# Graph layers: small operations divided anew over VectorE, ScalarE and GpSimd, with a new order of work

## The chip, the cores and the metric

One core of a Trainium2 chip. A core has TensorE (PE in the profile, PEld for its weight loads), VectorE (DVE), ScalarE (ACT), GpSimd (POOL) and SyncE (SP, here only issuing transfers). Each runs its own instructions in the order of its queue and waits for the others on semaphores. The metric is the time of one execution on the device, in microseconds, median of the runs.

## What is computed

32 graphs of 256 nodes with 256 features. With H the pattern of nonzero entries of `adj`, per graph (`g`):

```python
# layer 0: hypergraph convolution twice, a norm between, then residual and norm
w  = adj[g, 0]                        # first row: weights of the hyperedges
Dn = 1 / (H @ w)     (0 where the sum is 0)
Be = 1 / H.sum(0)    (0 where the sum is 0)
S  = H @ diag(Be) @ H.T
h  = relu(Dn * (S @ x @ W1.T) + b1)
h  = layer_norm(h) * gamma + beta
y  = Dn * (S @ h @ W2.T) + b2 + x
x1 = layer_norm(x + y)
# layer 1: graph convolution with self loops, A = max(H, I)
dinv = 1 / sqrt(A.sum(1))
a  = dinv * (A @ (dinv * x1)) @ W + b
out = layer_norm(x1 + tanh(a))
```

A norm is (x - mean) / sqrt(var + 1e-5).

## The kernel before

Everything is float32. A product of two float32 matrices is made of float32r parts: a value is split into `hi` (rounded) and `lo` (what is left), and three of the four part products are summed in PSUM. So almost every product has three helpers: ScalarE copies PSUM to `hi`, VectorE or GpSimd subtracts for `lo`, and TensorE goes on when `lo` is there.

TensorE's stages for one graph, 96 instructions in all, by the letters that the text uses: **S** = H diag(Be) H.T (8 matmuls of 258 columns), **U** = x.T S (12 of 256), **R1, R0** = U.T W1.T for the two halves of the nodes (6 each of 512), **V** = 8 transposes of the relu output `v` of 128x128, **W** = v G with G made of gamma and W2 (24 of 256), **Y** = S hw (12), **Z** = xd A (8), **A** = z W (12).

Software pipelining: a queue has slots t = -4 to 35, and in slot t each stage works on graph t plus its own offset. Slots in the middle run in a loop unrolled four times (`run_slots`, line 44). A slot of every engine is a list written by hand: the order in it is the order of the queue. TensorE's slot (line 676) is R1, R0 of graph t-1, Z of t-3, Y of t-2, V of t-1, A of t-3, U of t, W of t-1, S of t+1. Setup work (transposing W1 and G, splitting the weights) is placed in single slots at the start.

Names that the change and the text touch:

- `Hb` (L547, DVE): adj != 0 as bfloat16. SyncE transposes it by DMA into `HTb` (for the first three graphs TensorE does); ScalarE copies that to `HT` and sums it into `cnt` (L399).
- `Be` from `cnt` (L336 to L340, POOL: add TINY, power -1, copy to `Behi`), `Belo` and `HBlo` (L279, L283, POOL), `HBhi` (L419, ACT).
- `sc_in`, `sc_mask` (L503 to L505, DVE), `sc` = powers -1 and -0.5 (L303, POOL), `Dn` (L311, POOL).
- `Shi` (L373, ACT), `Slo` (L606, DVE); `uhi` (L425), `ulo` (L565); `z` (L601, L613, DVE) = Dn * R + b1; `v` = relu (L381, L390, ACT); `vhi` (L405, L409, ACT), `vlo` (L517, L525, DVE).
- Norm of v: bn_stats (L537, L625), bn_aggr (L553), then on POOL add eps (L297) and power -0.5 (L299). `hw` (L580, DVE), `hwhi` (L369, ACT), `hwlo` (L315, POOL).
- `xb` = 2x + b2 (L540, DVE). `y` (L496, DVE); its norm: bn_stats (L511), bn_aggr (L533), on POOL add eps, negate the mean, power, product (L288 to L293), then `x1` (L439, ACT).
- `xdhi` = x1 * dinv (L364, ACT), `xdlo` (L593, DVE: x1 * dinv - xdhi); `zhi` (L385, ACT), `zlo` (L489, DVE); `a_pre` (L572, DVE); `th` = tanh (L377, ACT); `res` (L323, POOL); norm as before (L559, L620, L327 to L332), `out_t` (L432, ACT).

Of the kernel before, what the change touches and what calls it, by code (L numbers as in the profile page):

```python
# [807 lines left out]
```

## Time and profile before

| | |
|---|---|
| median of 3 runs | 450.92 us (448.85 to 452.01) |
| the profiled execution | 450.27 us, of which the span from first to last instruction is 448.5 us |
| PE, PEld busy | 417.6 us (93%), 397.9 us (89%) |
| DVE busy | 406.4 us (91%) |
| ACT busy | 329.5 us (73%) |
| POOL busy | 376.6 us (84%) |
| granted TensorE clock, mean | 0.983 |
| chain that ended last | PE 91%, DVE 3%, POOL 2%, ACT 1%, issue 1%, DMA 1% |

A busy share alone says little here: five queues are more than 70% busy, and one of them sets the pace. The chain of work that ended last tells which; the table of stretches tells whether that holds from the first to the last slot.

### The profile page before, as it was taken

To read this page: it belongs to the slowest core of one execution; us is meant where nothing else is said; L and a number is where in the kernel's file an instruction comes from. 1 tells how busy PE (TensorE), PEld (TensorE's weight loads), DVE (VectorE), ACT (ScalarE), POOL (GpSimd) and SP (SyncE) were. 2 spreads that over 40 slices of the span, in tenths; PEclk is the share of its full clock that TensorE was granted. 3 is DMA by queue.
4 is the path that set the end of the run, shared out by engine and by line. 5 is a ranking of instruction groups with operands and counts; after the bars stand their busy time and mean duration, and the time that the engine had idled before them with its cause. 6 is when DMAs were issued, how large, how long until landed. Compare 5 with 4: busy or idle time off the path is not lost.

```text
span 448.5 us, 9650 instructions
## 1 busy us (share of the span) xinstructions
PE 417.6 (93%) x3104; PEld 397.9 (89%) x3104; DVE 406.4 (91%) x1072; ACT 329.5 (73%) x709; POOL 376.6 (84%) x719
## 2 busy tenths in 40 slices
PE   2889999999999999999999999999999999999741
PEld 2778999999999999999999999999999999999731
DVE  0978999999999999999999999999999999999751
ACT  3466777877788787877887788777887778776542
POOL 5547878998999999998999999999999999896543
PEclk9899999999999999999999999999999999999986
DMA  7812312333222223333222233323222232100002
GB/s 221 212 35 58 43 47 59 84 84 83 69 56 74 53 82 82 82 82 82 59 58 64 65 82 82 82 82 75 53 67 59 75 84 60 37 25 24 25 23 70
DMA packets 62168, 31.84 MB, mean 71 GB/s; under 512 B 35776, under 2 KB 61504, under 8 KB 62144
## 3 DMA queue, kind: packets, MB, share of 16 engines
q1 hardware_dynamic: 62144, 31.54, 28.0%
q8 instruction: 12, 0.20, 0.2%
q14 instruction: 12, 0.10, 0.1%
HBM read 19.33 MB, written 8.39 MB: 62 GB/s over the span
## 4 chain that ended last, share of the span: by engine, by line
PE 91%; DVE 3%; POOL 2%; ACT 1%; issue 1%; DMA 1%; ACTq 0%; POOLq 0%
PE ps L636 84%; PE ps L726 3%; PE ps L733 3%; DMA adj_t<-in_adj_dram 1%; DVE y L496 1%; DVE bn_y L511 0%; DVE vlo L525 0%; PE ps L651 0%; DVE xdlo L593 0%; POOL rs_o L330 0%; POOL res L323 0%; ACT x L439 0%; PE ps L718 0%; POOL HBlo L283 0%; ACT W1hi L348 0%
## 5 line engine op out<-in xcount | busy, mean ns | idle before, releaser
L315 POOL TENSOR_TENSOR hwlo<-hw,hwhi 128x512 fp32r<-128x512 f32 x32 | 48.2, 1505 | 15.0 <-ACT hwhi L369 15.0
L323 POOL TENSOR_TENSOR res<-x,th 128x512 f32<-128x512 f32 x32 | 41.6, 1300 | 8.4 <-ACT th L377 8.4
L439 ACT ACTIVATE x<-y,nb_y,rs_y 128x256 f32<-128x256 f32 x64 | 35.0, 594 | 15.5 <-POOL nb_y L293 15.5
L319 POOL TENSOR_TENSOR xlo<-x_t,xhi 128x512 fp32r<-128x512 f32 x32 | 42.3, 1322 | 0.0
L636 PE MATMUL ps<-Ghi,vhi 128*128 128x256 f32 x256 | 40.7, 281 | 1.7 <-DVE vlo L525 1.7
L636 PE MATMUL ps<-Ghi,vlo 128*128 128x256 f32 x256 | 40.8, 282 | 0.0
L636 PE MATMUL ps<-Glo,vhi 128*128 128x256 f32 x256 | 40.8, 282 | 0.0
L636 PE MATMUL ps<-W1hi,uhi 128*128 128x512 f32 x128 | 40.5, 398 | 0.0
L636 PE MATMUL ps<-W1lo,uhi 128*128 128x512 f32 x128 | 39.9, 393 | 0.0
L636 PE MATMUL ps<-W1hi,ulo 128*128 128x512 f32 x128 | 39.8, 392 | 0.0
L432 ACT ACTIVATE out_t<-res,nb_o,rs_o 128x256 f32<-128x256 f32 x64 | 35.0, 597 | 4.6 <-POOL nb_o L332 4.5
L385 ACT CAST zhi<-ps 128x512 fp32r<-128x512 f32 x32 | 18.8, 588 | 26.0 <-PE ps L636 25.7
L636 PEld LDWEIGHTS ps<-Ghi,vhi 128*128 128x128 f32 x256 | 34.7, 189 | 2.3 <-DVE vlo L525 1.5
L283 POOL TENSOR_TENSOR HBlo<-HT,Belo 128x512 fp32r<-128x512 f32 x32 | 33.6, 1051 | 2.5
L593 DVE SCALAR_TENSOR_TENSOR xdlo<-x,sc,xdhi 128x256 fp32r<-128x256 f32 x64 | 33.2, 559 | 2.0 <-ACT xdhi L364 2.0
L636 PEld LDWEIGHTS ps<-Glo,vhi 128*128 128x128 f32 x256 | 34.9, 188 | 0.0
L381 ACT ACTIVATE v<-z 128x512 f32<-128x512 f32 x32 | 20.3, 633 | 19.7 <-DVE z L601 19.7
L636 PEld LDWEIGHTS ps<-Ghi,vlo 128*128 128x128 f32 x256 | 34.8, 188 | 0.0
L419 ACT ACTIVATE HBhi<-HT,Behi 128x256 fp32r<-128x256 f32 x64 | 29.1, 504 | 6.9 <-POOL Behi L340 6.9
L636 PE MATMUL ps<-HBhi,HT 128*128 128x258 f32 x128 | 27.1, 294 | 6.3 <-POOL HBlo L283 4.2
L425 ACT CAST uhi<-ps 128x512 fp32r<-128x512 f32 x32 | 18.8, 586 | 19.0 <-PE ps L636 19.0
L636 PE MATMUL ps<-HT,xdhi 128*128 128x256 f32 x128 | 26.2, 287 | 6.7 <-DVE xdlo L593 6.7
(122 smaller groups left out, 1560.6 us busy)
## 6 DMA issues: line engine op xcount, KB each, us to landing
adj_t<-in_adj_dram SPq DMA_DIRECT2D x32, 256.0 KB, 2.8
x_t<-in_x_dram SPq DMA_DIRECT2D x32, 256.0 KB, 2.9
out_dram<-out_t SPq DMA_DIRECT2D x32, 256.0 KB, 2.2
wd_t<-in_adj_dram SPq DMA_DIRECT2D x64, 1.0 KB, 2.0
z<-in_L_gnn_W_dram SPq DMA_DIRECT2D x2, 512.0 KB, 5.0
HTb<-Hb SPq DMA_TRANSPOSE x58, 2.5
b_b<-in_L_gnn_b_dram SPq DMA_DIRECT2D x2, 256.0 KB, 6.5
x<-in_L_gnn_gamma_dram SPq DMA_DIRECT2D x1, 256.0 KB, 5.9
```

The source lines that it names most:

```text
L283: nc.gpsimd.tensor_tensor(HBlo[:, j2, :, 0:C], HT[:, j].bitcast(F32), Belo[:, j2].unsqueeze(2).to_broadcast([P, CT, C]), ALU.mult).then_in ...
L315: nc.gpsimd.tensor_tensor(hwlo[:, j2], hw[:, j2], hwhi[:, j2].bitcast(F32), ALU.subtract).then_inc(g_w, 1)
L319: nc.gpsimd.tensor_tensor(xlo[:, j2], x_t[:, j], xhi[:, j2].bitcast(F32), ALU.subtract).then_inc(g_x, 1)
L323: nc.gpsimd.tensor_tensor(res[:, j2], x1[:, j], th[:, j2], ALU.add).then_inc(g_res, 1)
L381: nc.scalar.activation(v[:, j2, 1], z[:, j2, 1], ACT.Relu).then_inc(a_relu1, 1)
L385: nc.scalar.copy(zhi[:, j2].rearrange("p t c -> p (t c)"), ps[:, Z_BANK]).then_inc(a_z, 1)
L419: last = nc.scalar.activation(HBhi[:, j2, e, 0:C], HT[:, j, e].bitcast(F32), ACT.Copy, scale=Behi[:, j2, e:e + 1].bitcast(F32))
L425: nc.scalar.copy(uhi[:, j2].rearrange("p t c -> p (t c)"), ps[:, U_BANK]).then_inc(a_u, 1)
L432: last = nc.scalar.activation(out_t[:, j2, c], res[:, j2, c], ACT.Identity, bias=nb_o[:, j2, c:c + 1], scale=rs_o[:, j2, c:c + 1])
L439: last = nc.scalar.activation(x1[:, j, c], y[:, j2, c], ACT.Identity, bias=nb_y[:, j2, c:c + 1], scale=rs_y[:, j2, c:c + 1])
L593: last = nc.vector.scalar_tensor_tensor(xdlo[:, j2, c], x1[:, j, c], sc[:, j, 2 + c:3 + c], xdhi[:, j2, c].bitcast(F32), ALU.mult, ALU.sub ...
L636: last = nc.tensor.matmul(out_ap, left(q), right(q), start=(n == 0), stop=(n == total - 1))
```

## The change

The three queues of small work are written anew, and TensorE's stages get new offsets and a new order.

- Slots run from -5 to 35. TensorE's slot is Y of t, Z of t-1, U of t+2, W of t+1, R1 and R0 of t+2, A of t-1, S of t+3, V of t+2. The number of matmuls per graph and their shapes stay.
- V transposes `z`, no longer relu(z): the relu is applied where PSUM is read (`vhi` by Relu on ACT, `vlo` by max and subtract on DVE). `v` is still made, for the statistics alone.
- `Hb` goes from DVE to ACT (Sign), `xb` from DVE to POOL (with x + b2/2, so y is half of what it was and its eps is a quarter; W2's factor is halved), `HT` is made with Abs.
- eps sits in the statistics: bn_stats writes 6 numbers, bn_aggr reads 9, of which the last three are constants. The three additions of eps on POOL go.
- The powers -1 on POOL become `reciprocal` on DVE (`icnt`, `idn`); `sc_mask` and `Dn` become one operation on DVE. `Behi` and the guarded count (`cntg`) go to ACT.
- The negated means and the shifts of two norms (`nm_y`, `nb_y`, `nm_o`, `nb_o`) go from POOL to ACT, the shifts as two instructions of one column each.
- `xd` = (y - mean) * (rs * dinv) is made straight from y on DVE (two TENSOR_SCALAR instructions), `xdhi` is one copy on ACT, `xdlo` one subtraction on POOL; `rsd` = rs_y * dinv is new on POOL.
- SyncE loads gamma, beta and W2 first, then `adj` of graph 0; x comes two slots later than adj.

```diff
@@ sync, slot @@
+    if at(t, -5):
+        sp.dma_start(gamma_b, row(gamma, DH)).then_inc(s_gb, 16)
+        sp.dma_start(beta_b, row(beta, DH)).then_inc(s_gb, 16)
+    if at(t, -5):
+        sp.dma_start(W2n[:], W2.rearrange("(t p) d -> p t d", p=P)).then_inc(s_w2, 16)
+    if live(t, 3):
+        sp.dma_start(x_t[:, j], x[g].rearrange("(t p) c -> p t c", p=P)).then_inc(s_x[j], 16)
...
+    if live(t, 4):
+        sp.dma_start(wd_t[:, j, 0], adj[g, 0].rearrange("(t p) -> p t", p=P),
+                     allow_slow_non_contiguous=True).then_inc(s_wd[j], 16)
+        sp.dma_start(wd_t[:, j, 1], diag_of(g), allow_slow_non_contiguous=True).then_inc(s_wd[j], 16)
...
+    if live(t, 5):
+        sp.dma_start(adj_t[:, j], adj[g].rearrange("(t p) c -> p t c", p=P)).then_inc(s_adj[j], 16)
+    if at(t, -4):
+        sp.dma_start(W1n[:], W1.rearrange("(t p) d -> p t d", p=P)).then_inc(s_w1, 16)
@@ gpsimd, slot @@
+    if live(t, 1):
+        nc.gpsimd.tensor_tensor(rs_v[:, j2], ag_v[:, j2, :, 1], half_pow[:], ALU.pow).then_inc(g_rsv, 1)
+    if live(t, 2):
+        nc.gpsimd.tensor_tensor(dinv[:, j], sc_in[:, j2, 2:4], half_pow[:], ALU.pow).then_inc(g_dinv, 1)
+    if live(t, 3):
+        nc.gpsimd.tensor_tensor(HBlo[:, j2, :, C], wd_t[:, j, 0], HBhi[:, j2, :, C].bitcast(F32),
+                                ALU.subtract).then_inc(g_wl, 1)
+    if live(t, 0):
+        nc.gpsimd.tensor_tensor(rs_y[:, j2], ag_y[:, j2, :, 1], half_pow[:], ALU.pow).then_inc(g_rsy, 1)
+    if live(t, 0):
+        nc.gpsimd.tensor_tensor(rsd[:, j2], rs_y[:, j2], dinv[:, j], ALU.mult).then_inc(g_rsd, 1)
+    if live(t, 3):
+        nc.gpsimd.tensor_tensor(Belo[:, j2], icnt[:, j2], Behi[:, j2].bitcast(F32), ALU.subtract).then_inc(g_bl, 1)
+    if live(t, 3):
+        nc.gpsimd.tensor_tensor(HBlo[:, j2, :, 0:C], HT[:, j].bitcast(F32),
+                                Belo[:, j2].unsqueeze(2).to_broadcast([P, CT, C]), ALU.mult).then_inc(g_hb, 1)
+    if live(t, 1):
+        nc.gpsimd.tensor_tensor(hwlo[:, j2], hw[:, j2], hwhi[:, j2].bitcast(F32), ALU.subtract).then_inc(g_w, 1)
+    if live(t, 0):
+        nc.gpsimd.tensor_tensor(xdlo[:, j2], xd[:, j2], xdhi[:, j2].bitcast(F32), ALU.subtract).then_inc(g_xd, 1)
+    if live(t, 3):
+        nc.gpsimd.tensor_tensor(xlo[:, j2], x_t[:, j], xhi[:, j2].bitcast(F32), ALU.subtract).then_inc(g_x, 1)
...
+    if live(t, 2):
+        nc.gpsimd.tensor_tensor(xb[:, j2], x_t[:, j], b2h_b[:], ALU.add).then_inc(g_xb, 1)
+    if live(t, -2):
+        nc.gpsimd.tensor_tensor(rs_o[:, j2], ag_o[:, j2, :, 1], half_pow[:], ALU.pow).then_inc(g_rso, 1)
+    if live(t, 4):
+        nc.gpsimd.tensor_tensor(HBhi[:, j2, :, C], wd_t[:, j, 0], ones_sq[:, 0:CT], ALU.mult).then_inc(g_wh, 1)
+    if live(t, -1):
+        nc.gpsimd.tensor_tensor(res[:, j2], x1[:, j], th[:, j2], ALU.add).then_inc(g_res, 1)
+    if at(t, -3):
+        nc.gpsimd.tensor_tensor(b2h_b[:], b2_b[:], halves[:].unsqueeze(2).to_broadcast([P, CT, D]), ALU.mult).then_inc(b2_half, 1)
@@ scalar, slot @@
...
+    if live(t, 3):
+        nc.scalar.copy(Behi[:, j2], icnt[:, j2]).then_inc(a_bh, 1)
...
+    if live(t, 4):
+        nc.scalar.activation(Hb[:, j2], adj_t[:, j], ACT.Sign).then_inc(a_h, 1)
...
+    if live(t, 1):
+        nc.scalar.copy(hwhi[:, j2], hw[:, j2]).then_inc(a_w, 1)
+    if live(t, 0):
+        nc.scalar.copy(xdhi[:, j2], xd[:, j2]).then_inc(a_xd, 1)
...
+    if live(t, -3):
+        nc.scalar.activation(nm_o[:, j2], ag_o[:, j2, :, 0], ACT.Copy, scale=-1.0).then_inc(a_nmo, 1)
...
+    if live(t, 3):
+        nc.scalar.copy(Shi[:, j], ps[:, S_BANK[0]:S_BANK[0] + 2, 0:C]).then_inc(a_s, 1)
+    if live(t, -3):
+            last = nc.scalar.activation(nb_o[:, j2, c:c + 1], nm_o[:, j2, c:c + 1], ACT.Copy, scale=rs_o[:, j2, c:c + 1])
...
+    if live(t, 2):
+        nc.scalar.activation(vhi[:, j2, 0:2].rearrange("p t c -> p (t c)"), ps[:, V_BANK[0]],
+                             ACT.Relu).then_inc(a_v0, 1)
...
+    if live(t, -3):
+            last = nc.scalar.activation(out_t[:, j2, c], res[:, j2, c], ACT.Identity,
+                                        bias=nb_o[:, j2, c:c + 1], scale=rs_o[:, j2, c:c + 1])
+    if live(t, 4):
+            last = nc.scalar.activation(HT[:, j, e], source, ACT.Abs, accum_out=cnt[:, j2, e:e + 1])
+    if live(t, 4):
+        nc.scalar.activation(cntg[:, j2], cnt[:, j2], ACT.Identity, bias=guard[:, 0:1]).then_inc(a_cg, 1)
+    if live(t, 0):
+        nc.scalar.activation(nm_y[:, j2], ag_y[:, j2, :, 0], ACT.Copy, scale=-1.0).then_inc(a_nmy, 1)
...
+    if live(t, -1):
+        nc.scalar.activation(th[:, j2], a_pre[:, j2], ACT.Tanh).then_inc(a_th, 1)
...
+    if live(t, 0):
+            last = nc.scalar.activation(nb_y[:, j2, c:c + 1], nm_y[:, j2, c:c + 1], ACT.Copy, scale=rs_y[:, j2, c:c + 1])
+    if live(t, 3):
+        nc.scalar.copy(uhi[:, j2].rearrange("p t c -> p (t c)"), ps[:, U_BANK]).then_inc(a_u, 1)
+    if live(t, 0):
+        nc.scalar.copy(zhi[:, j2].rearrange("p t c -> p (t c)"), ps[:, Z_BANK]).then_inc(a_z, 1)
@@ vector, slot @@
...
+    if live(t, 2):
+        nc.vector.tensor_scalar(sc_in[:, j2, 0:2], ps[:, S_BANK[0]:S_BANK[0] + 2, C], TINY, None, ALU.max)
...
+    if live(t, 0):
+            last = nc.vector.scalar_tensor_tensor(y[:, j2, c], ps[:, Y_BANK, c * D:(c + 1) * D], Dn[:, j, c:c + 1],
+                                                  xb[:, j2, c], ALU.mult, ALU.add)
+    if live(t, 3):
+        nc.vector.reciprocal(icnt[:, j2], cntg[:, j2]).then_inc(v_bi, 1)
...
+    if live(t, 1):
+            last = nc.vector.bn_aggr(ag_v[:, j2, c], bn_v[:, j2, c])
...
+    if live(t, 2):
+        nc.vector.tensor_tensor(ulo[:, j2].rearrange("p t c -> p (t c)"), ps[:, U_BANK],
+                                uhi[:, j2].rearrange("p t c -> p (t c)").bitcast(F32), ALU.subtract).then_inc(v_u, 1)
...
+    if live(t, 2):
+        nc.vector.reciprocal(idn[:, j2], sc_in[:, j2, 0:2]).then_inc(v_di, 1)
+    if live(t, -1):
+        nc.vector.tensor_tensor(zlo[:, j2].rearrange("p t c -> p (t c)"), ps[:, Z_BANK],
+                                zhi[:, j2].rearrange("p t c -> p (t c)").bitcast(F32), ALU.subtract).then_inc(v_z, 1)
...
+    if live(t, 1):
+            last = nc.vector.scalar_tensor_tensor(hw[:, j2, c], ps[:, W_BANK, c * D:(c + 1) * D],
+                                                  rs_v[:, j2, c:c + 1], bW_b[:], ALU.mult, ALU.add)
+    if live(t, 0):
+            last = nc.vector.tensor_scalar(xd[:, j2, c], y[:, j2, c], ag_y[:, j2, c, 0:1], rsd[:, j2, c:c + 1],
+                                           ALU.subtract, ALU.mult)
+    if live(t, 2):
+        nc.vector.scalar_tensor_tensor(Dn[:, j], ps[:, S_BANK[0]:S_BANK[0] + 2, C], 0.0, idn[:, j2],
+                                       ALU.is_gt, ALU.mult).then_inc(v_dn, 1)
...
+    if live(t, 3):
+        nc.vector.tensor_tensor(Slo[:, j], ps[:, S_BANK[0]:S_BANK[0] + 2, 0:C], Shi[:, j].bitcast(F32),
+                                ALU.subtract).then_inc(v_s, 1)
...
+    if live(t, 2):
+        nc.vector.scalar_tensor_tensor(vlo[:, j2, 0:2].rearrange("p t c -> p (t c)"), ps[:, V_BANK[0]], 0.0,
+                                       vhi[:, j2, 0:2].rearrange("p t c -> p (t c)").bitcast(F32), ALU.max,
+                                       ALU.subtract).then_inc(v_v0, 1)
...
```

In this extract a line `if live(t, n)` says that slot t works on graph t + n. Waits and index lines are left out; each operation waits for the ones that write what it reads. Relu into `v`, the statistics, `x1`, `HBhi`, `z` and `a_pre` are as before but in new places: on ScalarE `x1` comes before Sign, `HBhi` before `hwhi`, the two Relu into `v` just ahead of `Shi` and of `vhi`; on VectorE the order is sc_in, bn_stats of v (half 0), y, icnt, bn_aggr of v, bn_stats of y, ulo, bn_aggr of y, idn, zlo, the diagonal of HT, hw, xd, Dn, z (half 1), bn_stats of res, z (half 0), bn_aggr of res, bn_stats of v (half 1), Slo, a_pre, vlo twice. In the setup, G's products and its centring come first on VectorE (slot -5), W1's transposes follow S of graph 0 and the copy of HT of graph 1.

## Rows read from the trace of the kernel before

**Rows 1.** Table of stretches: us, busy us of each engine, then clock, DMA, GB/s.

```profile
91.00:195.00 104.00, 104.00 (x792) 99.89 (x791) 101.68 (x273) 83.52 (x181) 96.74 (x183) 1.00 0.29 72
...
416.00:429.00 13.00, 9.55 (x75) 8.74 (x73) 10.42 (x31) 6.89 (x13) 6.26 (x16) 1.00 0.06 20
...
429.00:436.00 7.00, 2.07 (x8) 1.78 (x8) 2.34 (x8) 3.47 (x7) 3.43 (x7) 0.78 0.11 37
```

**Rows 2.** Chain of work that ended last: start us, length us, what.

```profile
0.75 2.84 DMA adj_t<-in_adj_dram
...
8.94 2.06 PE ps L636 x8
...
49.66 11.82 PE ps L636 x88
...
392.25 11.80 PE ps L636 x88
...
429.94 1.10 ACT x L439 x2
...
436.41 2.94 PE ps L636 x12
```

**Rows 3.** Groups of ScalarE: shapes, count, busy us, mean ns, idle before.

```profile
L399 ACT ACTIVATE HT<-HTb 128x256 fp32r<-128x256 bf16 x58 | 23.3, 405 | 0.0
...
L399 ACT ACTIVATION_READ_ACCUMULATOR HT<-HTb 128x1 f32 x58 | 11.0, 189 | 0.0
...
L413 ACT CAST xhi<-x_t 128x512 fp32r<-128x512 f32 x32 | 20.2, 633 | 0.0
...
L409 ACT CAST vhi<-ps 128x512 fp32r<-128x512 f32 x32 | 18.9, 592 | 0.0
...
L419 ACT ACTIVATE HBhi<-HT,Behi 128x256 fp32r<-128x256 f32 x64 | 29.1, 504 | 6.9 <-POOL Behi L340 6.9
...
L432 ACT ACTIVATE out_t<-res,nb_o,rs_o 128x256 f32<-128x256 f32 x64 | 35.0, 597 | 4.6 <-POOL nb_o L332 4.5
...
L399 ACT ACT_TABLE_LOAD x1 | 1.3, 1283 | 0.7 <-PEq L797 0.7
```

**Rows 4.** Groups of VectorE.

```profile
L593 DVE SCALAR_TENSOR_TENSOR xdlo<-x,sc,xdhi 128x256 fp32r<-128x256 f32 x64 | 33.2, 559 | 2.0 <-ACT xdhi L364 2.0
...
L540 DVE SCALAR_TENSOR_TENSOR xb<-x_t,b_b 128x512 f32<-128x512 f32 x32 | 24.0, 751 | 0.0
...
L547 DVE TENSOR_SCALAR Hb<-adj_t 128x512 bf16<-128x512 f32 x32 | 14.1, 441 | 5.6 <-DMA adj_t<-in_adj_dram 5.6
...
L503 DVE TENSOR_SCALAR sc_in<-ps 128x2 f32<-128x2 f32 x32 | 4.7, 147 | 0.0
...
L525 DVE TENSOR_TENSOR vlo<-ps,vhi 128x512 fp32r<-128x512 f32 x32 | 21.7, 677 | 0.0
...
L613 DVE SCALAR_TENSOR_TENSOR z<-ps,Dn,b_b 128x512 f32<-128x512 f32 x32 | 23.9, 748 | 2.5 <-PE ps L636 1.8
```

**Rows 5.** Groups of GpSimd.

```profile
L323 POOL TENSOR_TENSOR res<-x,th 128x512 f32<-128x512 f32 x32 | 41.6, 1300 | 8.4 <-ACT th L377 8.4
...
L283 POOL TENSOR_TENSOR HBlo<-HT,Belo 128x512 fp32r<-128x512 f32 x32 | 33.6, 1051 | 2.5
...
L291 POOL TENSOR_TENSOR rs_y<-ve_y,half_pow 128x2 f32<-128x2 f32 x32 | 23.1, 722 | 0.0
```

**Rows 6.** Instructions in order of time, head: start us, length us.

```profile
13.24 0.69 DVE L452 SCALAR_TENSOR_TENSOR th<-z,x 128x512 f32<-128x512 f32 x1 [0.70 <-DMA x<-in_L_gnn_beta_dram]
...
15.29 1.38 POOL L283 TENSOR_TENSOR HBlo<-HT,Belo 128x512 fp32r<-128x512 f32 x1
...
15.70 1.26 DVE L547 TENSOR_SCALAR Hb<-adj_t 128x512 bf16<-128x512 f32 x1
```

**Rows 7.** The same view, tail.

```profile
416.12 0.60 PE L733 MATMUL ps<-ident,v 128*128 128x128 f32 x4
...
432.93 0.79 PE L636 MATMUL ps<-HT,xdhi 128*128 128x256 f32 x2 [4.94 <-DVE xdlo L593]
```

More of the change, by code:

```diff
@@ L98, in bass_resnorm_graph_layers @@
         cnt = sb("cnt", [P, 2, CT])
-        cnt1 = sb("cnt1", [P, 2, CT])
-        Be = sb("Be", [P, 2, CT])
+        cntg = sb("cntg", [P, 2, CT])
+        icnt = sb("icnt", [P, 2, CT])
         Behi = sb("Behi", [P, 2, CT], F32R)
@@ L393, in slot @@
+                if live(t, 4):
+                    g, j, j2 = t + 4, k, k % 2
                     if by_pe(g):
@@ L720, in slot @@
                     last.then_inc(p_ht, 1)
+                if live(t, 1):
+                    g, j2 = t + 1, (k + 1) % 2
+                    pe.wait_ge(v_v1, g + 1)
+                    for c in range(CT):
+                        cs = slice(c * P, (c + 1) * P)
+                        last = product(ps[:, W_BANK, c * D:(c + 1) * D],
+                                       three(lambda q: vhi[:, j2, q, cs], lambda q: vlo[:, j2, q, cs],
+                                             lambda q: Ghi[:, q], lambda q: Glo[:, q]), HT_)
+                    last.then_inc(p_w, 1)
@@ new lines, in slot @@
+                if at(t, -4):
+                    pe.wait_ge(a_h, 2)
+                    for e in range(CT):
+                        for c in range(CT):
+                            last = nc.tensor.transpose(psHT[1][:, e * C + c * P:e * C + (c + 1) * P],
+                                                       Hb[:, 1, c, e * P:(e + 1) * P], ident_bf[:])
+                    last.then_inc(p_ht, 1)
+                if live(t, 2):
+                    g, j2 = t + 2, k % 2
+                    pe.wait_ge(v_u, g + 1)
+                    product(ps[:, R_BANK[1], 0:DH],
+                            three(lambda q: uhi[:, j2, q, P:2 * P], lambda q: ulo[:, j2, q, P:2 * P],
+                                  lambda q: W1hi[:, q], lambda q: W1lo[:, q]), DT).then_inc(p_r1, 1)
@@ L721, in slot @@
+                if live(t, 2):
+                    g, j2 = t + 2, k % 2
+                    product(ps[:, R_BANK[0], 0:DH],
+                            three(lambda q: uhi[:, j2, q, 0:P], lambda q: ulo[:, j2, q, 0:P],
+                                  lambda q: W1hi[:, q], lambda q: W1lo[:, q]), DT).then_inc(p_r0, 1)
                 if live(t, -1):
                     g, j2 = t - 1, (k + 1) % 2
-                    pe.wait_ge(a_relu0, g + 1)
-                    for h in range(2):
-                        for c in range(CT):
-                            last = nc.tensor.transpose(ps[:, V_BANK[0], h * C + c * P:h * C + (c + 1) * P],
-                                                       v[:, j2, c, h * P:(h + 1) * P], ident[:])
```

868 lines of the change are left out of this document (389 added, 479 removed).

## The prediction

> **What bounds the kernel now.** I read the table of stretches first, then the chain of work that ended last, then the groups by shape of each engine, then the instructions in order of time at both ends. In the table TensorE is busy for 104.0 of 104.0 us in the middle, VectorE for 101.7, GpSimd for 96.7, ScalarE for 83.5, at a granted clock of 1.00 [rows 1]. Busy shares of matmuls can flatter, so the period is checked in the chain. There are 28 pieces of 88 matmuls, one per graph; from the start of the first (49.66) to that of the last (392.25) are 27 periods, so 342.59 / 27 = 12.69 us each [rows 2]. Of it 11.8 us are the 88 matmuls, the other 0.87 the eight transposes, and nothing is left: TensorE alone sets the pace. Weighting a 512-column matmul as two gives 11.82 / 100 = 0.118 us per 256 columns, from which the stages cost S 0.95, U 1.42, R 2.83, V 0.87, W 2.83, Y 1.42, Z 0.94, A 1.42.
>
> 32 graphs x 12.69 = 406 us. The span is 448.5. The 42.4 us between are head and tail, and only there can this change gain, since it takes nothing from TensorE.
>
> Up to 49.66 TensorE has done S four times, U, R and V three times, W and Y twice, Z once: 28.6 us of work, so the head loses 21.1. V of graph 31 ends at about 416.7 [rows 7]; A of graph 31 at 436.41 + 2.94 = 439.35 [rows 2]. In these 22.6 us it has W, Y, twice Z and three times A to do, 10.4 us, so the tail loses 12.3: among it one wait of 4.94 us for `xdlo` of the last graph [rows 7], and matmuls at a lower clock (granted mean 0.78 in that stretch [rows 1]; twelve matmuls in 2.94 us where 1.42 are usual [rows 2]). After it come 9.3 us from `a_pre` to the landed output.
>
> **The middle, part by part.** VectorE loses `xb` (0.75), `Hb` (0.44), two `xdlo` (2 x 0.56), `sc_mask` (0.15): 2.46 us per graph. It gains two reciprocals and `Dn` (the row for two columns, 0.147 each; a reciprocal is in no row, bounds 0.15 and the 0.44 of a 512-column operation), `xd` twice (no row of 256 columns; between 0.15 and 0.44, I take 0.28), and 0.07 on each `vlo`, if max-and-subtract costs what the three-operand `z` does (0.748 against 0.677) [rows 4]. That is 1.14, so VectorE falls from 12.4 us per graph (101.7 / 104 x 12.69) to about 11.1. It hides below TensorE before and after: worth 0.
>
> GpSimd loses the three additions of eps, two negations, two products, TINY, `Dn` and the `Behi` copy, and the powers of `Be`, at 0.2 to 0.7 each; it gains `xb` and `xdlo` at 1.3 each by the row of `res` [rows 5]. It stays near 11.5 to 12 of 12.69: worth 0, and with little room.
>
> ScalarE gains `Hb` (0.63), and eight small operations. Their price: 256 columns take 405 ns and 512 take 633, so 0.89 ns a column and 0.18 us for none; a pointer scale adds 504 - 405 = 0.10 [rows 3]. Hence 0.18 without, 0.28 with a pointer; an operation overlaps the next by 0.09, as two of 597 in 1.10 show [rows 2, 3], so they add 0.09 and 0.19. Bounds of what one adds: 0.09, and 0.50, a whole 256-column one. `xdhi` falls from 2 x 0.50 to 0.63. By these ScalarE goes from 10.2 to about 11.6 of 12.69.
>
> Busy sums do not decide a queue; loops do. The tightest that I find runs from the end of S(t+3) over ScalarE to the R that has to precede the next S. On ScalarE from `Shi` to `uhi`: `Shi`, relu, two `vhi`, `th`, `uhi` (3 x 0.59 + 0.59 + 2 x 0.63 = 3.62), two `out_t` (1.19), two `HT` with their read-outs (2 x 0.594 = 1.19), five small ones with a pointer and one without (1.58): 7.58, less 17 joints of 0.09: 6.05. Then `ulo` 0.68, R, A and S on TensorE 5.2, hand-overs 0.3 (my allowance). Sum 12.2 against 12.69: 0.47 us of room. Of this the six small ones add 1.04; at the lower bound (0.54) the room is 0.97, at the upper (3.0) the loop is 14.2. I take 12.2, since the intercept comes from rows of the same engine, and the middle stays at 12.69.
>
> The second place is the port. A VectorE operation, `Hb` at 15.70, took 1.26 us where 0.44 is its mean, beside `HBlo` of GpSimd, which ran from 15.29 to 16.67 [rows 4, 6]: it waited for that one's end. `xd` is of the same kind and now follows `rsd`, right after which GpSimd starts `HBlo` (1.05). Blocked, it ends 1.05 later, and so does z of half 0, on which V waits. GpSimd's and VectorE's loop (S end, ScalarE up to `th` 5.4, `res` 1.3, powers and `rsd` 2.5, `xd` 0.6, `Dn`, `z`, statistics, `z` 2.2) sums to 12.0, so 0.7 is covered and 0.35 us per graph would not be. I take it as not blocked, because `xd` is released 0.15 us before `HBlo` can start and its second instruction follows at once. The Trainium skill (GPSIMD Engine Reference, Specifications) says that GpSimd shares its SBUF interfaces with VectorE instructions in a two-port mode or with two SBUF inputs; the stretched `Hb` agrees, and by that rule the sum would be with the block, 28 x 0.35 = 10 us more.
>
> **The head.** Graph 0's `adj` landed at 0.75 + 2.84 = 3.59 [rows 2]. beta, nine blocks of 256 KB later in the same queue (x, adj, x, W1 and W2 of two blocks each, gamma, beta), landed at 13.24 [rows 6]: 1.07 us a block. Now gamma, beta and W2 (four blocks) come before `adj`: it lands at 7.9. W2 is there at 6.8; four products at 0.61 a start, the mean, the centring end at about 11.1. Behind them in VectorE's queue is `icnt`, whose own chain (Sign 0.63, transposes 0.6, HT 0.9, `cntg`) is ready at 10.5. Then `Behi`, Sign of graph 1 (ahead of `HBhi` in the queue), `HBhi` 0.9: S(0) starts at about 13.6, not 8.94 [rows 2]. It ends at 15.5; `Shi`, HT of graph 1, W1's transposes (18.9), W1hi and W1lo (21.3), `ulo`: R(0) starts at 22.1. R, S(1), V(0) end at 27.2. U(1), the transposes of graph 2, W(0), R(1), S(2), V(1) follow with about 1 us of stall, to 37.4; Y(0), U(2), W(1), R(2), S(3), V(2) without any, to 47.7. By then S four times, U, R, V three times, W twice, Y once are done, 26.2 us: lost 21.5, against 21.1. The later start is repaid by the smoother slots. Cost 0.4; by the bounds (`adj` not delayed: -3; W1's chain and another clock: +3).
>
> **The tail.** From the end of V(31): Y(30), Z(29) (2.4) now cover `vhi` and `vlo`, W(31) and A(29) end at 6.6. Y(31) waits for hw, hwhi, hwlo (0.9 + 0.62 + 1.3 and hand-overs after W at 5.2): starts 8.2, ends 9.65. Z(30) to 10.6; A(30) waits for `zlo`, which stands behind the statistics of y: 12.5 to 13.9. Z(31) waits for y 0.9, statistics 1.0, `rs_y` 0.72 (to 12.2), `rsd` 0.2, `xd` 0.5, `xdhi` 0.63, `xdlo` 1.3 and hand-overs: 15.6, against 6.6 us for the same stretch before, where x1 (1.10) and two `xdhi` stood in it [rows 2, 5]. A(31) ends at 19.7 with 12.8 us of work in it: 6.9 lost. Four gaps of 1.5 to 1.9 may lower the clock; I add 1.0. So 7.9 against 12.3, gain 4.4. The last norm gives up an addition and a product on GpSimd (0.4 with hand-overs) for two small ones on ScalarE: 0.
>
> **The sum.** 448.5 + 0 (middle) + 0.4 (head) - 4.4 (tail) = 444.5 of span, plus the 1.77 us between span and time (450.27 - 448.5) = 446.3; the profiled run is 0.65 below the median, so I give 446.5.
>
> **The rivals.**
> 1. *ScalarE's loop becomes the bound (slower).* For it: six small operations stand between `Shi` and `uhi`, and none of their kind is in the trace. Against it: 0.47 us of room. It decides once they cost over 0.08 us more each than I take. At 0.15 more each the period is 12.69 + 0.43, over 28 graphs +12 us: 458.
> 2. *`xd` is held at the port (slower).* +10 us: 456. Same sign, smaller chance.
> 3. *The tail's gain is given back in the head.* W1's chain, now behind HT of graph 1, costs 3 to 4 us: 450, no change.
> 4. *A second table.* The trace has one table load, 1283 ns [rows 3]. If Sign or Abs needs other tables than Tanh, at least two loads per graph, 2.6 us: ScalarE 14.2, +1.5 x 32: 495. The Trainium skill (ScalarE: Activation LUTs, Table sets: the hidden batching unit) has the cheap functions in every set, which speaks against it, and no run here shows Sign.
> 5. *Both ends are better.* `adj` is little delayed and the clock holds: 442.
>
> **How the numbers follow.** Forecast (444 to 448) 0.38; rival 5 0.18; rival 3 (448 to 452) 0.22; rival 1 0.12; rival 2 0.07; rival 4 0.03. About 1% (4.5 us, below 446.4 or above 455.4) is what a measurement of this kernel can tell from no change. The forecast lies on that border: half of it, rival 5 and a little of the rest give faster 0.42; slower 0.18 (most of rivals 1 and 2, and 4); within 1% 0.40. Range 442.5 to 454.5: it leaves out the two slow rivals' larger part and the table.
>
> **What would show it.** Middle: the pieces of the chain still 12.69 us apart, VectorE's busy share near 0.88, ScalarE's near 0.91; small ScalarE operations at 0.18 and 0.28; `xd` at 0.28. If the period is longer, TensorE's wait for `ulo` (rival 1) or for `z` (rival 2) is in the waits. Head: S(0) near 13.6, R(0) near 22. Tail: no wait of 4.9 us, four of under 2. Wrong it would be if Sign or the reciprocal cost much more than their rows, or if matmuls themselves run at another pace in the new order.

## The result, and the profile after

The changed kernel takes 460.99 us (459.23 to 461.3) where the kernel before takes 450.96 in the same comparison: ratio 1.0215, 95% interval 1.0176 to 1.0253. It is slower by 10 us. The prediction was 446.5, range 442.5 to 454.5.

First the page's line of busy times and its chain by engine, of the changed kernel.

```profile
span 459.4 us, 9723 instructions
...
PE 424.0 (92%) x3104; PEld 397.9 (87%) x3104; DVE 391.9 (85%) x1078; ACT 367.5 (80%) x965; POOL 349.3 (76%) x462
...
POOL 50%; PE 18%; issue 17%; DVE 8%; ACT 4%; DMA 1%; POOLq 0%; SPq 0%; ACTq 0%; DVEq 0%
```

Before, 91% of the chain was TensorE; now half of it is GpSimd, and TensorE's share of the chain is 18% though it is busy for 92% of the span. A chain that goes from engine to engine in every graph is a loop. Its period is read from the pieces that recur, here the idle piece ahead of `res`:

```profile
103.01 2.22 issue
...
116.20 2.20 issue
...
129.36 2.22 issue
...
366.50 2.22 issue
```

(366.50 - 103.01) / 20 = 13.17 us per graph, where [rows 2] give 12.69. The table of stretches (columns as in [rows 1]) shows the same stretch as there, and the two at the end:

```profile
91.00:195.00 104.00, 102.13 (x759) 96.04 (x758) 95.18 (x260) 89.05 (x237) 85.87 (x111) 1.00 0.27 72
428.00:442.00 14.00, 10.82 (x88) 10.38 (x88) 11.27 (x33) 10.42 (x26) 9.97 (x12) 1.00 0.11 39
442.00:450.00 8.00, 5.01 (x30) 4.52 (x29) 3.99 (x13) 6.41 (x18) 3.89 (x4) 0.85 0.09 33
```

TensorE now has gaps in the middle (102.13 of 104.00), at a granted clock of 1.00, while VectorE, ScalarE and GpSimd each have 8.8 us or more to spare. So a wait was made, not work. The view of waits names it, with total us, number and longest:

```profile
POOL res L327 <- ACT a_pre L442: 68.1, 31, 3.6
ACT xdhi L368 <- DVE xd L586: 30.8, 30, 1.3
...
PEld ps L791 <- DVE z L613: 12.4, 28, 0.5
ACT HT L426 <- PE ps L662: 12.1, 28, 1.4
...
PE ps L791 <- DVE z L613: 6.5, 28, 0.3
```

TensorE's weight load of V (L791) waits 12.4 / 28 = 0.44 us per graph for `z` of half 0; that is nearly the 0.48 by which the period grew. Why z is late stands in one slot, VectorE and GpSimd in order of time (columns as in [rows 6]):

```profile
200.99 0.20 POOL L289 TENSOR_TENSOR rsd<-rs_y,dinv 128x2 f32<-128x2 f32 x1
...
201.22 1.46 DVE L586 TENSOR_SCALAR xd<-y,ag_y,rsd 128x256 f32<-128x256 f32 x2 [0.32 <-POOL rsd L289]
...
201.41 1.12 POOL L297 TENSOR_TENSOR HBlo<-HT,Belo 128x512 fp32r<-128x512 f32 x1
...
202.60 0.15 DVE L592 SCALAR_TENSOR_TENSOR Dn<-ps,idn 128x2 f32<-128x2 f32 x1
...
202.85 0.75 DVE L600 SCALAR_TENSOR_TENSOR z<-ps,Dn,b_b 128x512 f32<-128x512 f32 x1
...
204.37 0.75 DVE L613 SCALAR_TENSOR_TENSOR z<-ps,Dn,b_b 128x512 f32<-128x512 f32 x1
...
205.17 0.66 PE L791 MATMUL ps<-ident,z 128*128 128x128 f32 x4 [0.23 <-DVE z L613]
```

`xd` of two instructions takes 1.46 us, and VectorE does nothing else from 201.22 to 202.6. Its tile view gives the shortest, the median and the longest of the 64, all of one shape; those are two kinds of duration, not one:

```profile
L586 DVE TENSOR_SCALAR xd<-y,ag_y,rsd x64: 401/414/1136, 44.4 to 442.3; 128x256 f32<-128x256 f32 x64
```

The first of a pair takes 0.41 and ends at 201.63. HBlo of GpSimd has begun at 201.41. The second ends 0.15 after HBlo does, where a free one takes 0.41 from its start: it was held until HBlo was nearly done. The pair takes 1.46 where two free ones take 0.73 (as in the tail). A held instruction counts as busy, so VectorE's 95.18 above holds this wait and does not show it. V, Y and Z follow z in TensorE's queue, and HT's copy on ScalarE waits for Z (the 12.1 above). From HT it goes over `cntg`, tanh, `res`, `rs_v`, `dinv`, `rs_y` and `rsd` back to `xd`: that is the loop of 13.17.

The whole of the 10 us is read from where V stands for graphs 2 and 31, written V(2) and V(31) (TensorE, in order of time):

```profile
47.99 0.60 PE L798 MATMUL ps<-ident,z 128*128 128x128 f32 x4
...
428.32 0.60 PE L798 MATMUL ps<-ident,z 128*128 128x128 f32 x4
```

V(2) ends at 48.59 with 26.2 us of work done: 22.4 lost, 1.3 more than the 21.1 before. From V(2) to V(31) it is 380.33; 29 graphs of 12.69 less one S (there is no graph 32) are 367.06: 13.3 more. V(31) ends at 428.92 and A(31) at 450.22, 21.3 with 12.8 of work: 8.5 lost, against 12.3, so 3.8 less. 1.3 + 13.3 - 3.8 = 10.8, and the spans differ by 459.4 - 448.5 = 10.9.

Of the prices, these groups answer to [rows 3] and [rows 4]:

```profile
L392 ACT ACTIVATE nb_o<-nm_o,rs_o 128x1 f32<-128x1 f32 x64 | 15.3, 289 | 0.8 <-POOL rs_o L319 0.6
L450 ACT ACTIVATE nb_y<-nm_y,rs_y 128x1 f32<-128x1 f32 x64 | 14.9, 280 | 0.0
...
L436 ACT ACTIVATE nm_y<-ag_y 128x2 f32<-128x2 f32 x32 | 6.0, 188 | 0.0
...
L353 ACT ACT_TABLE_LOAD x1 | 1.3, 1283 | 0.7 <-PEq L816 0.7
```

0.19 without a pointer, 0.28 to 0.29 with one, one table load: as priced.

### The profile page after: what moved, and what is told of

Same layout as the page of the kernel before. It is cut to its first block, busy times and chain, and to the rows that moved or that the text cites. A ratio compares the mean times of both kernels' runs of the same rounds, so it can differ in the third digit from the quotient of the medians.

```text
span 459.4 us, 9723 instructions
## 1 busy us (share of the span) xinstructions
PE 424.0 (92%) x3104; PEld 397.9 (87%) x3104; DVE 391.9 (85%) x1078; ACT 367.5 (80%) x965; POOL 349.3 (76%) x462
## 4 chain that ended last, share of the span: by engine, by line
POOL 50%; PE 18%; issue 17%; DVE 8%; ACT 4%; DMA 1%; POOLq 0%; SPq 0%; ACTq 0%; DVEq 0%
PE ps L662 15%; POOL res L327 6%; POOL hwlo L302 6%; POOL xb L315 6%; POOL HBlo L297 5%; POOL xdlo L306 4%; POOL rs_y L285 4%; POOL rs_v L272 4%; POOL dinv L276 4%; POOL xlo L310 4%; POOL rs_o L319 3%; DVE xd L586 2%; PE ps L791 1%; DMA z<-in_L_gnn_W_dram 1%; POOL rsd L289 1%
## 5 line engine op out<-in xcount | busy, mean ns | idle before, releaser
L327 POOL TENSOR_TENSOR res<-x,a_pre 128x512 f32<-128x512 f32 x32 | 41.4, 1292 | 68.1 <-ACT a_pre L442 68.1
L586 DVE TENSOR_SCALAR xd<-y,ag_y,rsd 128x256 f32<-128x256 f32 x64 | 44.0, 730 | 9.2 <-POOL rsd L289 9.2
L302 POOL TENSOR_TENSOR hwlo<-hw,hwhi 128x512 fp32r<-128x512 f32 x32 | 42.8, 1338 | 3.8 <-ACT hwhi L364 3.8
L368 ACT CAST xdhi<-xd 128x512 fp32r<-128x512 f32 x32 | 19.9, 621 | 30.9 <-DVE xd L586 30.8
L306 POOL TENSOR_TENSOR xdlo<-xd,xdhi 128x512 fp32r<-128x512 f32 x32 | 41.4, 1293 | 1.5 <-ACT xdhi L368 1.5
L315 POOL TENSOR_TENSOR xb<-x_t,b_b 128x512 f32<-128x512 f32 x32 | 41.8, 1306 | 0.0
L297 POOL TENSOR_TENSOR HBlo<-HT,Belo 128x512 fp32r<-128x512 f32 x32 | 35.5, 1110 | 2.5
L544 DVE TENSOR_TENSOR ulo<-ps,uhi 128x512 fp32r<-128x512 f32 x32 | 22.1, 692 | 14.1 <-ACT uhi L455 13.6
L386 ACT CAST Shi<-ps 128x512 fp32r<-128x512 f32 x32 | 18.8, 586 | 18.7 <-PE ps L662 18.7
L426 ACT ACTIVATE HT<-HTb 128x256 fp32r<-128x256 bf16 x58 | 23.7, 410 | 12.1 <-PE ps L662 12.1
```

Source lines behind the costliest of these rows:

```text
L297: nc.gpsimd.tensor_tensor(HBlo[:, j2, :, 0:C], HT[:, j].bitcast(F32), Belo[:, j2].unsqueeze(2).to_broadcast([P, CT, C]), ALU.mult).then_in ...
L302: nc.gpsimd.tensor_tensor(hwlo[:, j2], hw[:, j2], hwhi[:, j2].bitcast(F32), ALU.subtract).then_inc(g_w, 1)
L306: nc.gpsimd.tensor_tensor(xdlo[:, j2], xd[:, j2], xdhi[:, j2].bitcast(F32), ALU.subtract).then_inc(g_xd, 1)
L315: nc.gpsimd.tensor_tensor(xb[:, j2], x_t[:, j], b2h_b[:], ALU.add).then_inc(g_xb, 1)
L327: nc.gpsimd.tensor_tensor(res[:, j2], x1[:, j], th[:, j2], ALU.add).then_inc(g_res, 1)
L426: last = nc.scalar.activation(HT[:, j, e], source, ACT.Abs, accum_out=cnt[:, j2, e:e + 1])
```

## The experiments

**HBlo waits for xd.** If the hold is the cause, GpSimd waiting 0.8 us before HBlo should take it away, at no other cost.

```diff
@@ gpsimd, slot: ahead of HBlo @@
     pool.wait_ge(g_bl, g + 1)
+    if live(t, 0):
+        pool.wait_ge(v_xd, g - 2)
     nc.gpsimd.tensor_tensor(HBlo[:, j2, :, 0:C], ...)
```

> The changed kernel, with one wait more: GpSimd does not start HBlo of graph t+3 before both xd of graph t are done. Port theory: xd's second instruction (1.13 us in the changed kernel, the first 0.41) is held until HBlo ends; freed, the pair takes 0.73 instead of 1.46, the loop over xd, z, V, Y, Z, HT, tanh, res and the powers falls from 13.17 to 12.44, so TensorE's 12.69 sets the period again: 461 - 13 = 447.5 us, and TensorE no longer waits for z. ScalarE theory (the small operations between Shi and uhi are the bound): GpSimd only gets later, so 461 or more.

446.62 us (445.81 to 448.23), ratio 0.9933 (0.9913 to 0.9954) to the kernel before, so 14 us less than the changed kernel, by one more wait (13 if each is taken against the kernel before in its own comparison: 10.0 above it and 3.3 below). The chain, the tile view and HBlo's group:

```profile
46.46 11.85 PE ps L664 x88
...
390.08 11.86 PE ps L664 x88
```

```profile
L588 DVE TENSOR_SCALAR xd<-y,ag_y,rsd x64: 404/408/415, 42.3 to 428.0; 128x256 f32<-128x256 f32 x64
```

```profile
L299 POOL TENSOR_TENSOR HBlo<-HT,Belo 128x512 fp32r<-128x512 f32 x32 | 33.4, 1042 | 23.2 <-DVE xd L588 23.0
```

The period is (390.08 - 46.46) / 27 = 12.73, TensorE is the bound again, and no `xd` takes over 0.415. GpSimd idles 23 us for it, and TensorE's period does not show them. HBlo too is shorter, 1.04 against 1.11: unlike the prediction's picture, the hold went both ways.

**dinv late.** The power for `dinv` goes from its place ahead of `rsd` to just ahead of `res`, where GpSimd idles (the 68.1 us above).

```diff
@@ gpsimd, slot @@
-    if live(t, 2):                       # second in the slot
-        nc.gpsimd.tensor_tensor(dinv[:, j], sc_in[:, j2, 2:4], half_pow[:], ALU.pow).then_inc(g_dinv, 1)
...
+    if live(t, 2):                       # now just ahead of res
+        nc.gpsimd.tensor_tensor(dinv[:, j], sc_in[:, j2, 2:4], half_pow[:], ALU.pow).then_inc(g_dinv, 1)
     if live(t, -1):
         nc.gpsimd.tensor_tensor(res[:, j2], x1[:, j], th[:, j2], ALU.add).then_inc(g_res, 1)
```

> The changed kernel, with one GpSimd operation moved: the power dinv (0.66 us) goes from between rs_v and rs_y to just ahead of res, where GpSimd idles 2.2 us per graph. HBlo still starts right behind rsd. Port theory: xd stays held (pair 1.46), but the loop loses the 0.66: 13.17 - 0.66 = 12.51, under TensorE's 12.69, so about 447.5 us. This would say that the held xd costs only because the loop through it has no room. ScalarE theory: no change, 461. If what counts is that VectorE loses 0.73 us per graph, whatever the loop: 461 too.

474.30 us, ratio 1.0536 (1.0492 to 1.058), against 447.5 expected: a miss by 27 us, and the most telling one. In order of time, VectorE first, GpSimd second:

```profile
205.11 0.87 DVE L579 SCALAR_TENSOR_TENSOR hw<-ps,rs_v,bW_b 128x256 f32<-128x256 f32 x2
205.89 2.42 DVE L586 TENSOR_SCALAR xd<-y,ag_y,rsd 128x256 f32<-128x256 f32 x2
```

```profile
205.41 0.20 POOL L285 TENSOR_TENSOR rsd<-rs_y,dinv 128x2 f32<-128x2 f32 x1
...
205.83 1.04 POOL L293 TENSOR_TENSOR HBlo<-HT,Belo 128x512 fp32r<-128x512 f32 x1
206.83 1.33 POOL L298 TENSOR_TENSOR hwlo<-hw,hwhi 128x512 fp32r<-128x512 f32 x1
```

`rsd` is no longer what xd waits for; xd comes after `hw`, and HBlo starts 0.06 before it. Now both xd are held, the first by HBlo, the second by `hwlo`, which follows without a gap: 2.42 for the pair. The shorter chain to `rsd` bought nothing, since the wait sits where the two queues meet.

**HBlo in two halves.** Two instructions of 256 columns in place of one of 512.

```diff
-    nc.gpsimd.tensor_tensor(HBlo[:, j2, :, 0:C], HT[:, j].bitcast(F32),
-                            Belo[:, j2].unsqueeze(2).to_broadcast([P, CT, C]), ALU.mult).then_inc(g_hb, 1)
+    for e in range(CT):
+        last = nc.gpsimd.tensor_tensor(HBlo[:, j2, e, 0:C], HT[:, j, e].bitcast(F32),
+                                       Belo[:, j2, e:e + 1].to_broadcast([P, C]), ALU.mult)
+    last.then_inc(g_hb, 1)
```

> The changed kernel, with HBlo as two GpSimd instructions of 256 columns instead of one of 512. Port theory: xd's second instruction gets the port when the first half is done, about 0.5 us earlier: pair 0.95 instead of 1.46, loop 12.7, period 12.7 and 448 us; the pair's length tells the size of the hold directly. If xd is held for another reason than the one instruction under way, the pair stays at 1.46 and the time at 461. ScalarE theory: 461.

447.87 us, ratio 0.9938 (0.9912 to 0.9963). The mean of `xd` falls from 730 to 545 ns, the pair to about 1.05:

```profile
L588 DVE TENSOR_SCALAR xd<-y,ag_y,rsd 128x256 f32<-128x256 f32 x64 | 32.2, 545 | 9.1 <-POOL rsd L289 9.1
```

So the hold lasts as long as the one instruction that holds. Shorter by 0.4 it is hidden: 13.17 - 0.4 = 12.77 is about TensorE's 12.73, and the period read from the chain is 12.75.

**The room on ScalarE.** The first experiment, with eight more 2-column copies between `Shi` and `uhi`, written to a tile that nobody reads.

```diff
@@ scalar, slot: behind nm_y @@
+    for i in range(8):
+        nc.scalar.activation(scrap[:, i], ag_y[:, j2, :, 0], ACT.Copy, scale=-1.0)
```

> e1 with eight more two-column operations on ScalarE right behind nm_y, between Shi and uhi (copies into a tile that nobody reads). Each adds 0.09 to 0.10 by the prediction's price, 0.75 in all. The prediction gave this loop 0.47 us of room: then the period is 12.69 + 0.28 and the time 8 us above e1, 456. If the room is over 0.75, as e1. If small operations cost much more than priced, 465 and up.

461.05 us, ratio 1.0252 (1.0209 to 1.0296), period 13.19: slower as expected, but by 5 us more than the 456.

```profile
195.26 0.84 ACT L441 ACTIVATE scrap<-ag_y 128x2 f32<-128x2 f32 x8
196.01 0.61 ACT L447 ACTIVATE a_pre<-a_pre 128x512 f32<-128x512 f32 x1
```

The eight add 0.75, and the period 0.46: so 0.29 were covered. The prediction had 0.47, and the trace of the first experiment has 0.53: `ulo` ends at 205.08 and R1 starts at 205.65, less 0.04 of hand-over. The difference of 0.24 comes, by one slot of this trace, from gaps that the loop brings with it: HT waits 0.13 for Z, and the first two matmuls after the gap take 0.74 instead of 0.63. The loop of ScalarE is there, about where it was put; it was not what made the change slower.

**Two tensors from SBUF.** In the changed kernel, `xd` as the three-operand form that `y` and `hw` use.

```diff
-    last = nc.vector.tensor_scalar(xd[:, j2, c], y[:, j2, c], ag_y[:, j2, c, 0:1], rsd[:, j2, c:c + 1],
-                                   ALU.subtract, ALU.mult)
+    last = nc.vector.scalar_tensor_tensor(xd[:, j2, c], y[:, j2, c], ag_y[:, j2, c, 0:1],
+                                          rsd[:, j2, c:c + 1].to_broadcast([P, D]), ALU.subtract, ALU.mult)
```

> The changed kernel (460.99) with both `xd` instructions written as SCALAR_TENSOR_TENSOR, `rsd` spread over the 256 columns as second tensor from SBUF; same arithmetic, same place. Theory: VectorE's instruction is held by HBlo for whatever it does in SBUF, so the form does not matter. First one 0.47 us (the rows of `y` and `hw`, 256 columns, 0.471 and 0.477), the second held until HBlo ends and then 0.47 more: the pair 1.55 instead of 1.46, period 13.17 + 0.09 = 13.26, time 461 + 29 x 0.09 = 463.5. Rival, only the one-tensor form of before is held: the pair takes 0.87 to 0.94, the loop is 12.44 + 0.2 = 12.6, below TensorE's 12.73, and the time is 447.

465.43 us, ratio 1.0318 (1.0275 to 1.0361): held as well. The pair grew by 0.21, and the period by as much, to (415.48 - 80.87) / 25 = 13.38 between the `xd` pieces of the chain: the loop does pass through `xd`. The slot, VectorE and then GpSimd:

```profile
201.33 1.67 DVE L586 SCALAR_TENSOR_TENSOR xd<-y,ag_y,rsd 128x256 f32<-128x256 f32 x2 [0.31 <-POOL rsd L289]
```

```profile
201.52 1.19 POOL L297 TENSOR_TENSOR HBlo<-HT,Belo 128x512 fp32r<-128x512 f32 x1
202.68 1.48 POOL L302 TENSOR_TENSOR hwlo<-hw,hwhi 128x512 fp32r<-128x512 f32 x1
```

The pair takes 1.67, 0.12 more than expected, and both GpSimd operations are longer than when they run alone (1.04 and 1.30), as if each first had to let an `xd` end that came before it. z, `hw` and `y` are the same form but read one tensor from PSUM, and their means (751, 477, 472 ns in the changed kernel; 748 for z before [rows 4]) show no hold.

**With a row sum.** The same TENSOR_SCALAR with a sum of its output asked for. In this form the tensor written is not (y - mean) * rsd, so from `xd` on the values are others; shapes, order and waits are those of the changed kernel.

```diff
     last = nc.vector.tensor_scalar(xd[:, j2, c], y[:, j2, c], ag_y[:, j2, c, 0:1], rsd[:, j2, c:c + 1],
-                                   ALU.subtract, ALU.mult)
+                                   ALU.subtract, ALU.mult, accum_out=xsum[:, c:c + 1])
```

> The changed kernel with a row sum (accum_out, read by nobody) added to both `xd` TENSOR_SCALAR instructions, to see whether another variant of the same one-tensor operation is held too. If every form is held: pair 1.46 plus 0.1 to 0.2 for the read-outs, period 13.25 to 13.4, 463 to 468. If the sum takes the operation out of the fast form (its length would go from 0.41 to about 0.47) and only the fast form is held: pair 0.95 to 1.1, period 12.7 to 12.8, 447 to 450.

449.29 us, ratio 0.9963 (0.9937 to 0.9989), period near 12.75.

```profile
207.22 0.54 DVE L587 TENSOR_SCALAR_CACHE_REDUCE xd<-y,ag_y,rsd 128x256 f32<-128x256 f32 x1 [0.32 <-POOL rsd L290]
...
207.68 0.54 DVE L587 TENSOR_SCALAR_CACHE_REDUCE xd<-y,ag_y,rsd 128x256 f32<-128x256 f32 x1
```

```profile
207.41 1.04 POOL L298 TENSOR_TENSOR HBlo<-HT,Belo 128x512 fp32r<-128x512 f32 x1
```

A slower instruction, 0.54 instead of 0.41, starts in the middle of HBlo and neither is longer for it. So it is not the place or the tensor, but the form, against the theory of the experiment with two tensors: the kernel with the slower form is 11.7 us faster. The Trainium skill (SBUF — State Buffer, Who interferes with whom) says just this: VectorE and GpSimd share a pair of ports that an instruction takes for its whole length; `tensor_scalar` "(not the form that also writes out its accumulator)" can take it, as can an operation with two inputs in SBUF against a GpSimd one that reads SBUF, and "Issue order, not op shape, decides who blocks". The changed kernel (this form without a sum, held), the kernel with two tensors (held) and this one (not held) agree; so does the second experiment, where HBlo begins 0.06 ahead of the first `xd` and holds it too. No run here has a GpSimd operation that reads nothing from SBUF.

**Late dinv with HBlo waiting.** The first two edits together.

> Both earlier edits together: HBlo waits for xd (which gave 446.6) and the power for dinv stands just ahead of res (which alone gave 474.3). Theory, the loss of the late dinv was only that HBlo then stood beside both `xd`: with the wait none is held, the pair is 0.73, the period 12.73 and the time 446.6, within 1. Rival, the place of dinv costs by itself (`res`, the statistics and z of half 0 come 0.7 later than without): the period is 13.0 or more and the time 454 or more.

446.23 us, ratio 0.9905 (0.9868 to 0.9942), period 12.73, and no `xd` over 0.414:

```profile
L588 DVE TENSOR_SCALAR xd<-y,ag_y,rsd x64: 402/406/414, 42.1 to 427.8; 128x256 f32<-128x256 f32 x64
```

What cost 13 us alone costs nothing when HBlo waits: the whole loss of the second experiment was the hold.

**Another head.** The first experiment, and `adj` of graphs 0 and 1, W1 and x ahead of gamma, beta and W2; G's products behind `Slo` of graph 0, its transposes behind U. The edit is shortened here to where each piece stands.

```diff
@@ sync @@
-    if at(t, -5):     # gamma, beta, W2: first in the queue
+    if at(t, -3):     # gamma, beta, W2: behind x of graph 0
@@ vector @@
-    if at(t, -5):     # Gn, Bn, g_mean, centring: ahead of icnt of graph 0
+    if at(t, -3):     # the same, then b_sq, behind Slo of graph 0
@@ tensor @@
-    if at(t, -5):     # transposes of G
+    if at(t, -2):     # the same, behind U of graph 0
@@ scalar @@
-    if at(t, -3):     # Ghi ahead of W1hi
+    if at(t, -3):     # Ghi behind uhi of graph 0, waits for g_ps
```

> HBlo waits for xd, and a head in another order: SyncE loads adj of graphs 0 and 1, W1 and x of graph 0 first, then gamma, beta and W2; the products for G and its centring stand behind Slo of graph 0 on VectorE, the transposes of G behind U of graph 0, Ghi behind uhi of graph 0. The middle and the tail are unchanged. If the late adj and the queue behind G's products set the start: adj(0) lands at 3.6 as before the change, S(0) starts at about 9 (instead of 13.5), W1lo comes behind G's centring (W2 lands at 12.2, centred at 15.8) at 17, R(0) at 17.5 instead of 20.7, and everything up to the end is 3 us earlier: 443.6. Rival: the later graphs' loads or the colder clock take it back before V(2), as the later start was repaid in the changed kernel: R(0) earlier, V(2) not, 446.6.

443.95 us (442.78 to 445.46), ratio 0.9844 (0.9809 to 0.9878): the fastest so far, 2.7 us under the first experiment where 3 were expected (3.4 if each is taken against the kernel before in its own comparison). S(0) starts at 8.18, R(0) at 18.44. The pieces of 88 start 1.95 us earlier than in the first experiment:

```profile
44.51 11.85 PE ps L667 x88
...
388.13 11.86 PE ps L667 x88
```

R(0) is 2.2 earlier (20.66 there) and the middle 1.95: the stages up to V(2) took back 0.3 only.

**Fillers at both ends.** The last kernel, with small products where TensorE is idle.

```diff
@@ tensor: in five places of the queue, 20, 16 and three times 14 @@
+    for i in range(14):
+        nc.tensor.matmul(ps[:, 1, 0:P], ident_bf[:], ident_bf[:], start=True, stop=True)
```

(The last of these stands in two slots, so there are four groups of 14.)

> The kernel with the other head (443.95), and idle stretches of TensorE at both ends filled with small bf16 products of the identity that nobody reads: 20 and 16 of 128 columns in the head (behind the transposes of graph 0 and behind S of graph 0), 14 in each of the four gaps of the tail. In the profiles so far the eight transposes of W1 took either 1.94 or 1.07 us and the twelve matmuls of the last A either 2.94 or 1.71, without any difference in the code before them; in the profile of the kernel that this one starts from both were long. Theory: what TensorE did just before decides the granted clock, so both are short here, 0.9 and 1.2 us less: the profile's span goes from 443.3 to 441.2, the median by as much less as the share of executions that had the long ones, to 442 to 443. Rival: the clock does not follow such fillers, or they stand in the way of the next stage (0.06 us each at full clock, 0.1 to 0.12 at the lower one, 14 in gaps of 1.4 to 1.7): 444 or more.

443.72 us (443.21 to 445.72), ratio 0.9832 (0.9799 to 0.9865): no difference that shows from the kernel with the other head; 442 to 443 was expected. The chain's last A, in the first experiment, in the one with the other head, and the matmuls in the head of this one:

```profile
433.13 1.71 PE ps L664 x12
```

```profile
431.19 2.94 PE ps L667 x12
```

```profile
10.04 1.93 PE L797 MATMUL ps<-ident_bf 128*128 128x128 bf16 x16
12.27 1.15 PE L804 MATMUL ps<-ident,z 128*128 128x128 f32 x8 [0.30 <-issue]
```

In this profile the transposes of W1 (L804) took 1.15 instead of 1.94, and the last A 1.71 at a granted clock of 1.00 instead of 2.94 at 0.50; the span is 442.3 instead of 443.3. That the fillers did it is not shown: without any, five of these profiles have the transposes at 1.07 and four the last A at 1.71. And they had a price: the sixteen took 0.12 each and ended at 11.97, so W1's transposes began 0.56 later. By the median it is a draw.

## Why the prediction was wrong

**The step that failed** is one sentence of the middle: "I take it as not blocked, because `xd` is released 0.15 us before `HBlo` can start and its second instruction follows at once." Both observations came out (xd began 0.19 before HBlo; nothing of VectorE lies between the two xd), but the conclusion does not follow: two instructions take the port twice. HBlo arrives during the first (201.41 against its end at 201.63) and has it next. What was needed was a head start of about the first instruction's length, 0.41, and the prediction itself had only 0.15. The row to decide it lay in [rows 6]: `Hb` held to HBlo's end, in the kernel before. The chance of 0.07 was far too small beside a row that showed the mechanism at work with the same GpSimd operation.

**The price of that rival** was 0.35 us per graph; it is 0.48 (13.17 - 12.69), 13.3 us over the middle instead of 10. Two sizes were off, in opposite directions. The hold adds 0.73, not 1.05: HBlo has run for about 0.14 when the second `xd` is ready, and that one ends 0.15 after HBlo instead of 0.41 after it. The loop without it was put at 12.0 and is, by this sum, 13.17 - 0.73 = 12.44: a pair of xd is 0.73 and not 0.6, and V, Y and Z on TensorE, for which HT waits (12.1 us in 28 graphs), were left out of it. So 12.69 - 12.44 = 0.25 of the hold is covered and 0.48 is not.

**The middle otherwise.** Without the hold (first experiment) it is as predicted: TensorE sets 12.73 (12.69 predicted; its 88 matmuls take 11.86 instead of 11.80). Per graph, VectorE has 92.70 / 104 x 12.73 = 11.3 us (11.1 predicted), ScalarE 91.39 / 104 x 12.73 = 11.2 (11.6), GpSimd 86.97 / 104 x 12.73 = 10.6 (11.5 to 12, too high).

```profile
91.00:195.00 104.00, 104.00 (x780) 99.24 (x779) 92.70 (x270) 91.39 (x245) 86.97 (x118) 1.00 0.27 72
```

(The row is the first experiment's.) **Rival 1**, ScalarE's loop, was wrong for this kernel and right as a limit: eight more small ones reach it.

**The head.** S(0) at 13.60 (13.6 predicted), R(0) at 22.75 (22.1), the loss 22.4 (21.5). The bound "`adj` not delayed: -3" was tried by the kernel with the other head: -2.7. **Rival 3** (W1's chain costs the tail's gain) did not happen; the head costs 1.3 of the 3.8 gained in the tail.

**The tail.** From the end of V(31) to that of A(31) 19.7 were predicted and 1.0 added for the clock; 21.3 were measured, 1.1 of them by the clock (the last A took 2.84 where 1.71 is the time at a granted clock of 1.00); the four gaps ahead of Y, A, Z and A are there, of 1.43 to 1.67:

```profile
437.17 0.51 PE L662 MATMUL ps<-hwhi,Shi 128*128 128x256 f32 x2 [1.50 <-POOL hwlo L302]
441.49 0.51 PE L662 MATMUL ps<-Whi,zhi 128*128 128x256 f32 x2 [1.67 <-DVE zlo L562]
444.75 0.50 PE L662 MATMUL ps<-HT,xdhi 128*128 128x256 f32 x2 [1.56 <-POOL xdlo L306]
447.38 0.69 PE L662 MATMUL ps<-Whi,zhi 128*128 128x256 f32 x2 [1.43 <-DVE zlo L562]
```

So the wait of 4.94 us of [rows 7] is gone, and the gain was 3.8 of 4.4. The first experiment, whose last A ran at full clock (414.06 + 0.60 to 434.84), took 20.2. **Rival 4** (a table) did not happen. **Rival 5** needs an early `adj`, which the change doesn't have; the kernel that has it comes near its 442, at 443.95.

Without the hold the forecast would have been good, 446.5 against 446.62 measured with one wait more, but partly by luck. In the first experiment V(2) ends at 46.46 (47.7 predicted), V(31) comes 368.2 later (367.06), and A(31) 20.2 after that (20.7): 1.2 and 0.5 less at the ends, 1.1 more in the middle. Against the kernel before in its own comparison it gained 3.3 us, not 4.4. A small slip stands in the sum as well: 446.3 and 0.65 make 446.9, not 446.5.

## What to carry to other kernels

When an operation is moved to VectorE or GpSimd, lay the two queues side by side at that place and ask of every pair that can meet: is the VectorE one a TENSOR_SCALAR from SBUF to SBUF (without a sum), or does it read two tensors from SBUF? If so, count it as held until the GpSimd instruction that is ahead is done, once for each instruction in a row, and take from the trace whether what waits for it has that much room. A cure can be cheaper than a new order: a wait on the engine that has time (0.8 us of GpSimd per graph gave 14 us), a shorter holder, or a slower form that leaves the port alone, where one writes what is wanted (the one tried here did not). And a row that shows a mechanism at work weighs more than an argument from 0.15 us of head start.
